# Contractions over 64 rows for q and k, and statistics, sigmoid and a rank product moved in a transformer block kernel

### What does this kernel compute?

```python
xh = x.reshape(Bx, Tx, d, N_HEADS)                 # 8 sequences, 512 tokens, d = 8, 16 heads
q = einsum('btqh,qdh->btdh', xh, w_q).reshape(Bx, Tx, Dx)     # k and v alike
x1, x2 = q[..., 0::2], q[..., 1::2]                # rope, for q and k
q = stack([x1 * cos - x2 * sin, x1 * sin + x2 * cos], axis=-1).reshape(Bx, Tx, Dx)
attn = softmax(where(causal, q @ k.T * gamma, -inf))          # over all 128 channels
x = x + ga * (attn @ v)
h = layernorm(x) * (1 + cb) + sb
logits = h @ gate_w                                # 32 experts, the largest is taken
xs = h * sigmoid(max(logits))                      # rows sorted by expert, grouped products, silu
x = x + gb * (shared(h) + routed(xs))
```

### What was edited?

The normalised rows are written with the even channels first, so that the turned rows hold the even channels in partitions 0 to 63 and the odd ones in 64 to 127. A head has only even or only odd channels, so each of p0 (from the even ones) and p1 (from the odd ones) is a contraction over 64 rows that gives its 64 channels twice, and the tables of cosines and sines are loaded to suit. The pair is issued as four products of 256 columns, in turn from the upper and the lower rows, into two banks; p2 and p3 alike, in one step with p0 and p1. The first norm's statistics of batches 2 to 4 are taken in step 0 and those of 5 to 7 in step 1, between the third and fourth rotary product. The sigmoid of the top logit is 0.5 tanh(x/2) + 0.5 on ScalarE, in place of an exponential there and two operations on VectorE. The product of ranks and one-hot rows goes from VectorE to GpSimd, between two scatters, and the rest of the ranks' work follows it behind two operations of the shared expert. Half of the loads of the projection weights are issued by ScalarE.

```diff
 Q_USES = in_order(lambda b: [
-    ("p3", b), ("pv", b), ("down", b - 3), ("s0", b - 2), ("p0", b + 1), ("p1", b + 1),
-    ("s1", b - 2), ("p2", b + 1), ("s2", b - 2), ("s3", b - 2)])
+    ("pv", b), ("down", b - 3), ("s0", b - 2), ("p0", b + 1), ("p1", b + 1),
+    ("s1", b - 2), ("p2", b + 1), ("p3", b + 1), ("s2", b - 2), ("s3", b - 2)])
...
-                to, full = product_bank(f"p{n}", b)
-                nc.tensor.matmul(to[:, :], w_qk[:, n], ht[:, b.k % 2], start=True, stop=True).then_inc(full, 1)
+                banks = [product_bank(f"p{2 * n + m}", b) for m in range(2)]
+                for part in range(2):
+                    cols = slice(part * T // 2, (part + 1) * T // 2)
+                    for m, (to, full) in enumerate(banks):
+                        rows = slice(m * HALF, (m + 1) * HALF)
+                        last = nc.tensor.matmul(to[:, cols], w_qk[rows, n], ht[rows, b.k % 2, cols], start=True, stop=True)
+                        if part:
+                            last.then_inc(full, 1)
...
+            def own_ranks_of(b):
+
+                pool.wait_ge(ranks_made, b.count(1, 1))
...
+                nc.gpsimd.tensor_tensor(own_rank[:, :, :], ranks[:, b.k % 2, 0:TILES], onehot[:, b.k, 0:TILES], ALU.mult
+                                        ).then_inc(own_ranks, 1)
...
                 if in_range(b + 2, NB):
                     value_weights(b + 2)
+                if in_range(b + -2, NB):
+                    own_ranks_of(b + -2)
                 if in_range(b + -4, NB):
                     scatter(b + -4, 3)
...
-                nc.scalar.activation(top_exp[:, b.k % 2], top_logit[:, b.k % 2], ACT.Exp, scale=-1.0).then_inc(sig_exp, 1)
+                nc.scalar.activation(top_exp[:, b.k % 2], top_logit[:, b.k % 2], ACT.Tanh, scale=0.5).then_inc(sig_tanh, 1)
+                act.wait_ge(sig_tanh, b.count(1, 1))
+                nc.scalar.activation(score[:, b.k % 2], top_exp[:, b.k % 2], ACT.Identity, bias=half_col[:, :], scale=0.5
+                                     ).then_inc(score_done, 1)
...
-                    dest = normed2[:, j] if n else normed[:, b.k % 2, j]
+                    dest = normed2[:, j] if n else normed[:, b.k % 2, j].rearrange("p (two i) -> p i two", two=2)
...
                     rope_part(b, 2)
+                for early in {0: (2, 3, 4), 1: (5, 6, 7)}.get(b.k, ()):
+                    statistics(At(early), 0)
+                if in_range(b, NB):
+                    rope_part(b, 3)
                 if in_range(b + -3, NB):
                     ranks_out(b + -3)
...
                     shared_act(b + -3, 2)
                     shared_act(b + -3, 3)
+                if in_range(b + -3, NB):
+                    positions(b + -3)
                 if in_range(b + -2, NB):
                     choose(b + -2)
-                if in_range(b, NB):
-                    rope_part(b, 3)
...
-                if in_range(b + 2, NB):
-                    statistics(b + 2, 0)
-
+                if b.k == -1:
+                    statistics(At(1), 0)
```

More of the change, by code:

```diff
@@ L104, with halves @@
     ("n2", b - 1)])
+HALF = D // 2
+def halves(ap):
+    return ap.rearrange("p (i two) -> p two i", two=2)
 Q_USES = in_order(lambda b: [
-    ("p3", b), ("pv", b), ("down", b - 3), ("s0", b - 2), ("p0", b + 1), ("p1", b + 1),
-    ("s1", b - 2), ("p2", b + 1), ("s2", b - 2), ("s3", b - 2)])
+    ("pv", b), ("down", b - 3), ("s0", b - 2), ("p0", b + 1), ("p1", b + 1),
+    ("s1", b - 2), ("p2", b + 1), ("p3", b + 1), ("s2", b - 2), ("s3", b - 2)])
 LAYER_NORMS = in_order(lambda b: [(1, b - 1), (0, b + 2)])
@@ L147, in block_program @@
         w_v_full = sb("w_v_full", [P, D])
-        w_qk = sb("w_qk", [P, 4, D])
+        w_qk = sb("w_qk", [P, 2, D])
         w_value = sb("w_value", [P, 2, D])
@@ L200, in block_program @@
         stats = sb("stats", [P, 2, TILES, 6])
-        mean_var = sb("mean_var", [P, 2, TILES, 2])
+        mean_var = sb("mean_var", [P, NB + 1, TILES, 2])
         var_eps = sb("var_eps", [P, 2, TILES])
@@ L210, in block_program @@
         top_exp = sb("top_exp", [P, 2, TILES])
-        top_den = sb("top_den", [P, TILES])
+        half_col = sb("half_col", [P, 1])
         score = sb("score", [P, 2, TILES])
@@ L287, in block_program @@
         consts_made = sem("consts_made")
-        CONSTS = 7
+        CONSTS = 8
         pool_consts = sem("pool_consts")
@@ L300, in block_program @@
         wv_ready = sem("wv_ready")
-        stat_done = sem("stat_done")
-        aggr_done = sem("aggr_done")
+        stat_done = [sem("stat_done_first"), sem("stat_done_second")]
+        aggr_done = [sem("aggr_done_first"), sem("aggr_done_second")]
         eps_done = sem("eps_done")
@@ L320, in block_program @@
         top_done = sem("top_done")
-        sig_exp = sem("sig_exp")
+        sig_tanh = sem("sig_tanh")
         score_done = sem("score_done")
@@ L324, in block_program @@
         rank_step = sem("rank_step")
+        ranks_made = sem("ranks_made")
+        own_ranks = sem("own_ranks")
         sort_step = sem("sort_step")
@@ L400, in row_starts, with mean_var_of @@
             return starts
+        def mean_var_of(b, n):
+            return mean_var[:, NB if n else b.k]
         def layer_norm_turn(b, n):
@@ L406, in block_program, with load_weight_rows @@
         block = ctx.enter_context(nc.Block())
+        def load_weight_rows(engine, m):
+            for n, w in enumerate((w_q, w_k, w_v)):
+                engine.dma_start(w_rep[m * HALF:(m + 1) * HALF, n],
+                                 w.rearrange("q d h -> q (d h)").unsqueeze(1).broadcast_to([HEAD_D, HEADS // 2, D])
+                                 ).then_inc(s_weights, 16)
         @block.sync
@@ L412, in _ @@
             sp.dma_start(tok[:, 0, :, C_BASE:C_BASE + D], x_tok[:, 0]).then_inc(s_x[0], 16)
[L414 to L418, removed]
+            load_weight_rows(sp, 0)
+            rows_2i = table.rearrange("(i two) n -> two i n", two=2)
+            sp.dma_start(tab[:, 0:C_HEAD], table[:, 0:C_HEAD]).then_inc(s_table, 16)
+            sp.dma_start(tab[:, C_HEAD:C_COS], rows_2i[:, :, C_HEAD:C_COS]).then_inc(s_table, 16)
             sp.dma_start(sel_sb[:, :, :], sel).then_inc(s_sel, 16)
-            sp.dma_start(tab[:, C_COS:], table[:, C_COS:]).then_inc(s_angles, 16)
+            sp.dma_start(tab[0:HALF, C_COS:C_REV], rows_2i[0, :, C_COS:C_REV]).then_inc(s_angles, 16)
+            sp.dma_start(tab[HALF:P, C_COS:C_SIN], rows_2i[1, :, C_SIN:C_REV]).then_inc(s_angles, 16)
+            sp.dma_start(tab[HALF:P, C_SIN:C_REV], rows_2i[1, :, C_COS:C_SIN]).then_inc(s_angles, 16)
+            sp.dma_start(tab[:, C_REV:], table[:, C_REV:]).then_inc(s_angles, 16)
             sp.dma_start(w_router[:, :], gate_w).then_inc(s_router, 16)
@@ L444, in _ @@
             sp.wait_ge(rows_full, NB // 2)
-            sp.wait_ge(w_made, 3)
+            sp.wait_ge(w_made, 5)
             sp.wait_ge(blank_kept, 16)
@@ L511, in _ @@
             pool.wait_ge(pool_consts, 1)
-            pool.wait_ge(s_table, 16)
+            pool.wait_ge(s_table, 32)
             for made, column in ((ident_b, C_ID), (upper_b, C_UP), (mask_b, C_MASK)):
@@ L516, in rstd_of @@
             def rstd_of(b, n):
-                pool.wait_ge(aggr_done, layer_norm_turn(b, n))
-                nc.gpsimd.tensor_scalar(var_eps[:, n], mean_var[:, n, :, 1], EPS, None, ALU.add).then_inc(eps_done, 1)
+                pool.wait_ge(aggr_done[n], b.count(1, 1))
+                if n == 0 and b.k > 0:
+                    pool.wait_ge(norm1_done, b.count(1, 0))
+                nc.gpsimd.tensor_scalar(var_eps[:, n], mean_var_of(b, n)[:, :, 1], EPS, None, ALU.add).then_inc(eps_done, 1)
                 pool.wait_ge(eps_done, layer_norm_turn(b, n))
@@ L544, in rotate @@
                                         ).then_inc(rot_done, 1)
+            def own_ranks_of(b):
+                pool.wait_ge(ranks_made, b.count(1, 1))
+                if b.k == 0:
+                    pool.wait_ge(rank_step, 2)
+                else:
+                    pool.wait_ge(rank_step, b.count(3, 1))
+                nc.gpsimd.tensor_tensor(own_rank[:, :, :], ranks[:, b.k % 2, 0:TILES], onehot[:, b.k, 0:TILES], ALU.mult
+                                        ).then_inc(own_ranks, 1)
             def scatter(b, j):
@@ L601, in _ @@
             for n, part in enumerate((0, 1, 3, 4)):
-                nc.tensor.matmul(BR[:, n * NB:(n + 1) * NB], wmod_sb[:, part * D:(part + 1) * D], c_silu[:, :],
-                                 start=True, stop=True)
+                of_part = wmod_sb[:, part * D:(part + 1) * D]
+                for m in range(2) if n < 2 else ():
+                    nc.tensor.matmul(BR[m * HALF:(m + 1) * HALF, n * NB:(n + 1) * NB], of_part[:, m::2], c_silu[:, :],
+                                     start=True, stop=True)
+                if n >= 2:
+                    nc.tensor.matmul(BR[:, n * NB:(n + 1) * NB], of_part, c_silu[:, :], start=True, stop=True)
```

(66 more changed lines are left out.)

### Where does the old version spend its time?

How to read it: one execution, slowest core, us unless ns; L and a number is a source line. 1 busy time by engine, 2 the same in 40 slices (tenths; PEclk the granted TensorE clock), 3 DMA queues, 4 the chain that set the end, 5 groups by cost and what they waited for, 6 DMA issues and landing times.

```text
span 273.2 us, 5275 instructions
## 1 busy us (share of the span) xinstructions
PE 247.1 (90%) x1540; PEld 193.8 (71%) x1540; DVE 192.9 (71%) x674; ACT 111.5 (41%) x315; POOL 125.3 (46%) x147
## 2 busy tenths in 40 slices
PE   1689999999999999999999879998999999999940
PEld 1425586869779688797788867545999998776730
DVE  2633679899999999998888895662666655755540
ACT  2025545454372464534727142104444444455520
POOL 1331436341323735825444176350466655775570
PEclk9997999999999999999999997999999999999995
DMA  6999999999000110101139033237888899410000
GB/s 158 300 341 349 321 323 348 345 290 294 3 2 1 60 59 29 61 29 59 60 114 310 2 117 136 99 115 251 254 259 276 264 365 315 132 34 9 10 9 4
DMA packets 32535, 44.44 MB, mean 163 GB/s; under 512 B 4140, under 2 KB 27704, under 8 KB 32248
## 3 DMA queue, kind: packets, MB, share of 16 engines
q1 hardware_dynamic: 28920, 35.65, 42.9%
q0 software_dynamic: 3584, 8.42, 8.6%
HBM read 29.14 MB, written 19.11 MB: 177 GB/s over the span
## 4 chain that ended last, share of the span: by engine, by line
PE 60%; DMA 11%; issue 9%; DVE 9%; POOL 6%; ACT 2%; SPq 0%; POOLq 0%; DVEq 0%
PE bank L651 12%; PE bank L740 8%; DMA out<-tok 7%; PE bank L694 7%; PE bank L672 6%; PE bank L752 5%; POOL out L589 4%; PE bank L681 3%; PE bank L875 3%; PE bank L870 2%; PE bank L899 2%; PE bank L712 2%; PE bank L658 2%; PE bank L616 2%; DMA w_gu<-in_L_wmod 1%
## 5 line engine op out<-in xcount | busy, mean ns | idle before, releaser
L589 POOL DMA_INDIRECT out<-tok x48 | 47.4, 987 | 35.9 <-issue 18.5
L543 POOL TENSOR_TENSOR arena<-arena 128x512 f32<-128x512 f32 x16 | 20.3, 1268 | 45.9 <-issue 36.4
L556 POOL DMA_INDIRECT sorted_rows<-tok,pos_all x32 | 32.0, 1001 | 13.9 <-issue 7.3
L651 PE MATMUL bank<-arena,w_qk 128*128 128x512 f32 x64 | 35.6, 666 | 1.1 <-ACT arena L944 0.9
L740 PE MATMUL bank<-ht,w_sgu 128*128 128x256 f32 x128 | 33.3, 386 | 1.6 <-DVE sh_act_t L1249 0.9
L1381 DVE TENSOR_TENSOR tok<-tok,bank 128x256 f32<-128x256 f32 x48 | 20.1, 420 | 20.0 <-ACT tok L1071 14.6
L870 PE MATMUL bank<-tok,w_gu 128*128 128x128 f32 x256 | 33.9, 275 | 0.0
L899 PEld LDWEIGHTS bank<-arena,tok 128*128 128x128 f32 x192 | 26.4, 191 | 10.0 <-issue 9.0
L870 PEld LDWEIGHTS bank<-tok,w_gu 128*128 128x128 f32 x256 | 31.1, 192 | 0.2 <-issue 0.2
L899 PE MATMUL bank<-arena,tok 128*128 128x128 f32 (+1 forms) x192 | 29.5, 276 | 1.6 <-ACT tok L1076 1.1
L1071 ACT ACTIVATE tok<-bank 128x256 f32<-128x256 f32 x48 | 18.5, 385 | 26.5 <-PE bank L870 17.0
(11 more groups left out here) (137 smaller groups left out, 462.3 us busy)
## 6 DMA issues: line engine op xcount, KB each, us to landing
tok<-sorted_rows SPq DMA_DIRECT2D x48, 192.5 KB, 4.1
sorted_rows<-w_gu SPq DMA_DIRECT2D x1, 6352.5 KB, 24.2
w_gu<-in_L_ffn_routed_gate_w SPq DMA_DIRECT2D x4, 1024.0 KB, 13.1
w_gu<-in_L_ffn_routed_up_w SPq DMA_DIRECT2D x4, 1024.0 KB, 12.1
sorted_rows<-sorted_rows SPq DMA_DIRECT2D x16, 192.5 KB
tok<-in_L_attn_x SPq DMA_DIRECT2D x8, 256.0 KB, 5.3
out<-tok POOLq DMA_INDIRECT x48
tab<-in_table SPq DMA_DIRECT2D x1, 528.5 KB, 4.7
```

Of the source, the lines that this page charges most:

```text
L543: nc.gpsimd.tensor_tensor(qkt[:, b.k % 2, m], rope_parts[:, 2 * m], rope_parts[:, 2 * m + 1], ALU.add).then_inc(rot_done, 1)
L556: nc.gpsimd.indirect_dma_start(out=sorted_rows, out_offset=bass.IndirectOffsetOnAxis(ap=pos_all[:, b.k, j:j + 1], axis=0), in_=tok[:, b.k, ...
L589: nc.gpsimd.indirect_dma_start(out=out_rows, out_offset=bass.IndirectOffsetOnAxis(ap=rows_in[:, o.k % RING, C_NUM:C_NUM + 1].bitcast(I32), ...
L651: nc.tensor.matmul(to[:, :], w_qk[:, n], ht[:, b.k % 2], start=True, stop=True).then_inc(full, 1)
```

### How fast was the old version?

| | before |
|---|---|
| median of 3 runs | 275.99 us (275.37 to 276.71) |
| profiled execution | 274.98 us |
| its span | 273.2 us |
| TensorE (PE) busy | 247.1 us, 90% |
| VectorE (DVE) busy | 192.9 us, 71% |
| GpSimd (POOL) busy | 125.3 us, 46% |
| ScalarE (ACT) busy | 111.5 us, 41% |
| chain that ended last, by engine | PE 60%, DMA 11%, issue 9%, DVE 9%, POOL 6%, ACT 2% |
| q and k products, L651 | 64 records, 35.6 us |

### Faster or slower?

Run time went up by 2.9%.

The changed kernel takes 284.76 us (median of 4 runs, 283.62 to 288.67) beside 276.35 us for the kernel before on the same chip: a ratio of 1.0293 with a 95% interval of 1.024 to 1.0345, so about 8 us slower where 4.5 us less were forecast. The run of 288.67 us counts as slow, and the ratio leaves it out. The span of the profiled execution is 281.8 us.

A forecast was written before the change was run, and what follows sets the result against it. It took TensorE and VectorE, both nearly full in the middle attention batches, as the limits. Up to 8 us gained in six or so full batches, less 3.5 for filling, gave about 4.5 us net: 271.5 us, range 266 to 277.

The forecast's parts named there:

- the four save about 1.3 us a batch: TensorE's q and k products, 3.54 us a batch: overlapping halves cut a pair from 1.77 to about 1.1 us.
- a little less: Full batches' gain of up to 8 us, slightly reduced: both banks must be free before a pair, and VectorE waits for it.
- VectorE has to give as much: Attention batches: VectorE, nearly full, must lose as much work as TensorE; it loses over 1.4 us in later batches.
- the 1.4 us of VectorE's work: VectorE, later batches: product of ranks 0.29 us, two small sigmoid operations and four statistics 1.1 us go, together over 1.4.
- The filling of the pipeline: First two steps: three batches' statistics, at least 3.4 us, precede the first scores; 3 to 4 us lost.
- The strongest way to the other side: TensorE's 64-row halves run one after the other, saving nothing: about 279 us; slower by over 0.5% had chance 0.17.
- GpSimd's product of ranks and the sigmoid: GpSimd's product waits between scatters, taken as nothing; VectorE loses the ranks' product, 0.29 us, and two small sigmoid operations.

### Why the forecast of a faster kernel was wrong

The main cause of the 8 us: the contractions over 64 rows, which were to shorten the batches, cost the kernel 5.7 us. With pairs over 64 rows, but the statistics and the loads of the table as before, the kernel took 279.85 us; with single products over all 128 rows in the old order, and otherwise the same, 274.16 us. Beside the kernel before on the same chip that is 1.0176 and 0.9969. The early statistics add 3.3 us (283.1 us with pairs, early statistics and the table in two loads), and the six loads of the table 1.7 us (284.76 us). These two sizes are differences of medians from different sets of runs; by the ratios (1.0297 with two loads, 1.0293 with six) the loads cost nothing, and what shows their cost is the trace. By TensorE's timeline the first q and k products of batch 4 start at 71.78 us in the kernel before (71.94 in the chain of waits), and in these four kernels, in that order of the additions, at 71.92 us without pairs, 74.97 with them, 78.56 with the early statistics and 79.81 with the loads. So of the 5.7 us of the contractions about 3 stand before batch 4, and the rest in the batches behind it, which take 18.69 us each for 17.81.

**The step that failed: "the four save about 1.3 us a batch".** That a pair of half contractions overlaps was right: a pair took 1.11 us where two products took 1.77. But TensorE's busy time fell by 0.34 us a batch only (53.56 to 52.54 us in three batches), and 1.13 us of idle time came in, so that a batch took 18.65 us and not 17.86. Three things were left out.

- A change between contractions over 64 and over 128 rows is not free. With single products, a product over 64 rows took 1.05 us where one over 128 took 0.86, and what came behind it took 0.2 us more, 0.69 us a batch in all. The weights of what follows were loaded only as the product ended, where over all rows they were loaded 0.58 us before its end. With these single products the kernel went from 274.16 to 279.76 us; 2.0 us of that stand before batch 1, where the gate rows' records took longer for a reason that is not known. Behind the pairs of the changed kernel what followed took about 0.1 us more. The Trainium skill, on the page "TensorEngine Tiling (Array Packing)", section Key Properties, says that changing the tiling mode drains TensorE. The trace agrees, and among single products puts about 0.2 us on each side of each change.
- Both banks taken at once was called "a little less". It put VectorE in the chain: TensorE waited twice a batch for the shared expert's activation to free a bank, 0.8 us a batch, and once for a rotary product, 0.33 us. Before, each product took its bank as it came free, and TensorE had no idle time in three batches. With VectorE's waits filled by other work the kernel got slower, 284.8 us for 279.85, since that work then stood in front of TensorE.
- The fourth product left its old place. There it had covered ScalarE's copy of the turned probabilities; in the changed kernel the values' records behind that place took 2.00 us for 1.72.

**"VectorE has to give as much" was no limit that was reached.** VectorE had 1.1 us a batch less to do in the changed kernel, and it was worth nothing: with the statistics back in the later batches a batch took 18.70 us and without them 18.65; with single products over 64 rows, 18.51 us both ways. TensorE, or the chain through both, set the pace. So the 1.4 us of VectorE's work that the forecast counted could be no gain unless TensorE's part fell by as much.

**The filling of the pipeline was forecast at 3 to 4 us, and the early statistics cost 3.6 us up to batch 4** (78.56 less 74.97 us), 3.3 us in the medians; with the six loads in place, 2.7 us up to batch 4 (79.81 less 77.07) and 2.9 in the medians. That term was about right. Left out beside it were the six loads of the table: they stand in SyncE's queue ahead of the inputs, whose arrival let batch 1's statistics begin at 18.48 us in place of 16.50. With the table in two loads they began at 17.17 us, batch 4 1.25 us sooner, and the kernel took 283.1 us.

**The strongest way to the other side was named with the wrong mechanism.** It asked for halves that run one after the other, and gave 279 us for that. They ran side by side, and the kernel was slower than that all the same.

**GpSimd's product of ranks and the sigmoid cost nothing, as taken,** and brought nothing that can be told from zero: with them, and all rows, the ratio to the kernel before was 0.9969 (0.9937 to 1.0001).

What stays open: how fast pairs would be in an order that has none of these waits (the two orders tried took 293.56 and 304.8 us), and why the work behind the batches took 1.65 us less in the changed kernel.

### What carries over to other kernels?

Before a product is made smaller, look at what stands beside it on the engine: a few half contractions strewn among full ones pay for each change, up to 0.2 us on either side here, and may give back all that the overlap earns. Where one engine had no idle time and another little, work taken from the second was worth nothing here, and a grouping that needs two buffers at once turned the second into a wait of the first: count what must be free before the group can start. Work moved to the front of a software pipeline was paid in full there; it is given back behind only if that engine sets the pace, and it did not.

### What did the runs show of the hardware?

VectorE's normalisation stood still beside GpSimd's sum. With the fourth rotary product made earlier, the sum of 128 by 512 elements (1.27 us) fell on it, and one operation of 128 by 128, usually 0.39 us, took up to 1.37 us; the mean of the changed kernel is 558 ns for 351 before. Without the stride it is 505 ns, and four operations took 2.19 us in one batch and 1.22 in another; in the kernel whose normalisations stood behind the sums, the first norm's four took 1.17 us, and the second norm's four 1.11 us in two batches and 2.81 in the one in which the sum and a scatter met them. The Trainium skill, on the page "SBUF — State Buffer", section "SBUF: two separate sides", says that GpSimd and some kinds of VectorE's operations share a pair of ports as an exclusive lock, held for a whole instruction. The trace agrees with that. It did not set the time of the changed kernel: with the first normalisation moved away from that sum, ahead of the third rotary product, the mean came down to 485 ns and the kernel took 286.26 us.

The even-and-odd writing of the normalised rows, 256 bytes apart, cost next to nothing: 1.27 us for four operations with it and 1.22 without, in batches where GpSimd's sum was not beside them.
